# State scans on one Trainium2 core: half of the products with B made token-major and transposed back, half of the products with C on GpSimd

## The chip, the cores and the metric

The kernel runs on one core of a Trainium2 chip. The metric is the device time of one execution in microseconds; the profile is one further execution, recorded by the hardware profiler. The engines of the core are TensorE (PE in the rows; PEld is its weight load), VectorE (DVE), ScalarE (ACT), GpSimd (POOL) and the queue that issues the DMAs (SP). They run side by side and wait for each other by semaphores only.

## What is computed

The whole program is a residual chain of six blocks over 1024 tokens of width 512 (16 sequences of 64). Two of the blocks are state-space layers, and the change touches these alone:

```python
x = x + _L0_xattn_ref(_layernorm(x, axis=-1), ctx_4096, ctx_4096, ...)
x = x + _L0_attn_ref(_layernorm(x, axis=-1), ...)      # 512 channels, 16 states
x = x + _L0_ffn_ref(_layernorm(x, axis=-1), ...)
x = x + _L1_xattn_ref(_layernorm(x, axis=-1), ctx_4096, ...)
x = x + _L1_attn_ref(_layernorm(x, axis=-1), ...)      # 1024 channels, 16 states
x = x + _L1_ffn_ref(_layernorm(x, axis=-1), ...)
```

The recurrence of a state-space layer, for channel d, state n and token t, restarts at each sequence:

```python
dA = jnp.exp(dt[..., None] * A)
dBx = dt[..., None] * B[:, :, None, :] * x[..., None]

def step(h, inp):
    dA_t, dBx_t, C_t = inp
    h = dA_t * h + dBx_t
    y = jnp.einsum('bdn,bn->bd', h, C_t)
    return (h, y)
```

B and C have one value per token and state, shared by all channels; dt and x have one per token and channel.

## The kernel before

Channels lie on the 128 partitions and tokens along the free axis. `scan_states` works on four chunks of 128 channels and on one half of the tokens (`HALF`, 512) at a time. It is called three times: once from `l0_mamba` (names `BS_...`) and twice from `l1_mamba` (`ES_...`, groups 0 and 1). A call has 128 steps, in the order half, state n, chunk c. This text calls the four steps of one n a state; there are 32 of them per call. A step is:

- ScalarE: `dA = exp(A[:, n] * delta)` (L206), into one of two PSUM buffers. The first token of each sequence is left at the zero that a memset put there.
- GpSimd: `dBx = du * B` (L234), where `du = dt * x` and the row of B is broadcast over the partitions by a DMA. There are six buffers (`NS`), and GpSimd waits for the scan six steps back.
- VectorE: the scan `h = dA * h + dBx` along the tokens (L265), then the product `hc = h * C` (L276). In the last chunk (`LASTC`) the scan writes `h_sb` in SBUF, and the product `hcp` is GpSimd's (L225).
- TensorE: adds the product to `acc[:, c]` by a matmul with the identity (L309).

VectorE works in pairs of steps: scan s, scan s+1, then the products of these two. `h` has two buffers, so that a scan never waits for the product right before it. ScalarE waits for the scan two steps back. After the last state of a half VectorE adds the skip term (`finish`, L282), `LAG` steps late, and in `l1_mamba` GpSimd multiplies by the gate (`gated_output`, L215). SP reloads the rows of B and C (ring of `NR` = 4) behind waits for the products that used them.

Each engine takes its instructions strictly in the order in which its block of the code issues them; no scheduler moves anything. Ahead of each call a block computes `delta` and `du` by a softplus on ScalarE (L919 to L923) and two VectorE instructions per chunk (L2216, L2219 in `l1_mamba`), with a barrier between the blocks.

Of the kernel before, what the change touches and what calls it, by code (L numbers as in the profile page):

```python
# [8 lines left out]
ALU = mybir.AluOpType  # L9
# [149 lines left out]
def scan_states(nc, consts, tag, delta, du, A, rows, q0, CN, skip, skip_col, out, gate=None):  # L159

    with ExitStack() as stack:
        r = Region(nc, stack, tag)
        NS, NH, LAG = 6, 4, 3
        LASTC = CN - 1
        acc = r.ps("acc", [P, CN, HALF])
        dA = r.ps("dA", [P, 2, HALF])
        h = r.ps("h", [P, 2, HALF])
        h_sb = r.sb("h_sb", [P, 2, HALF])
        dBx = r.sb("dBx", [P, NS, HALF])
        hc = r.sb("hc", [P, NH, HALF])  # L170
        hcp = r.sb("hcp", [P, 2, HALF])
        cleared, da_ready, dbx_ready = r.sem("cleared"), r.sem("da_ready"), r.sem("dbx_ready")
        h_ready, hc_ready, summed = r.sem("h_ready"), r.sem("hc_ready"), r.sem("summed")
# [4 lines left out]
        on_dve = [s for s, (half, n, c) in enumerate(STEPS) if c != LASTC]  # L178
        nth_dve = {s: k for k, s in enumerate(on_dve)}
        nth_pool = {s: k for k, s in enumerate(s for s in range(len(STEPS)) if s not in nth_dve)}  # L180
# [7 lines left out]
        with nc.Block() as block:  # L188
            @block.sync
            def _(sp):  # L190
                for k in range(2 * N_STATE):
                    q = q0 + k + NR
                    if q < rows.total:
                        sp.wait_ge(dbx_ready, CN * (k + 1))
                        rows.load_b(sp, q)
                        sp.wait_ge(hc_ready, (CN - 1) * (k + 1))
                        sp.wait_ge(hcp_ready, k + 1)
# [12 lines left out]
            @block.gpsimd  # L210
            def _(pool):
# [5 lines left out]

                def times_c(s):
# [3 lines left out]
                    if k >= 2:  # L222
                        pool.wait_ge(summed, s - 2 * CN + 1)
                    pool.wait_ge(rows.c_in[q % NR], 16 * (q // NR + 1))
                    nc.gpsimd.tensor_tensor(hcp[:, k % 2, :], h_sb[:, k % 2, :], rows.C[:, q % NR, :],  # L225
                                            ALU.mult).then_inc(hcp_ready, 1)

                for s, (half, n, c) in enumerate(STEPS):
                    q = ring_q(half, n)
                    if s >= NS:  # L230
                        pool.wait_ge(h_ready, s - NS + 1)
                    if c == 0:
                        pool.wait_ge(rows.b_in[q % NR], 16 * (q // NR + 1))
                    nc.gpsimd.tensor_tensor(dBx[:, s % NS, :], tokens(du, c, half), rows.B[:, q % NR, :],  # L234
                                            ALU.mult).then_inc(dbx_ready, 1)
                    if s - NS + 1 in nth_pool:
                        times_c(s - NS + 1)
                    if gate is not None and s - NS - 2 * LAG in LAST:
                        gated_output(s - NS - 2 * LAG)
                for s in nth_pool:  # L240
                    if s + NS > len(STEPS):
                        times_c(s)
                if gate is not None:
                    for s in LAST:
                        if s + NS + 2 * LAG >= len(STEPS):
                            gated_output(s)

            @block.vector
            def _(dve):
                nc.vector.memset(dA[:, :, :], 0.0).then_inc(cleared, 1)  # L250

# [2244 lines left out]
```

## Time and profile before

| | us |
|---|---|
| median of three runs | 4128.81 (4125.58 to 4133.58) |
| the profiled execution, its own time | 4122.34 |
| its span in the profile | 4120.6 |
| first scan of `l0_mamba` to its last product | 1162.8 to 1365.8 |
| first scan of the two calls of `l1_mamba` to the last product | 3542.5 to 3986.6 |
| busy, whole span: PE / DVE / ACT / POOL | 3570.2 / 2294.5 / 1378.3 / 1416.9 |

A row of the order of time reads: start, length, engine, line and operation, names and shapes, how many instructions were merged (x), and in brackets the idle time ahead and what ended it. Consecutive instructions of one engine can overlap by some hundredths of a microsecond, so the length of a merged row is less than the sum of its parts. A matmul of f32 operands leaves two records of TensorE, a transpose one.

### The profile page before, as it was taken

How to read it: one execution, taken by the hardware profiler on the slowest of the kernel's cores; microseconds unless marked ns; L12 is line 12 of the kernel's file. 1: busy time of each engine (PE TensorE's matmuls, PEld its weight loads, DVE VectorE, ACT ScalarE, POOL GpSimd, SP SyncE). 2: the span in 40 equal slices, each digit the busy share in tenths (PEclk: the TensorE clock that was granted, in tenths of full speed). 3: DMA queues.
4: the chain of work that ended last, by engine and by line, in shares of the span. 5: the costliest groups of instructions: out<-in, count | busy, mean ns of one | idle time of the engine just before them, and what ended most of it. 6: DMA issues, size and time to landing. Idle time of an engine off the chain costs nothing. (4 is left out here: it accounts for less than half of the span.)

```text
span 4120.6 us, 72579 instructions
## 1 busy us (share of the span) xinstructions
PE 3570.2 (87%) x31360; PEld 2375.8 (58%) x31360; DVE 2294.5 (56%) x2669; ACT 1378.3 (33%) x1804; POOL 1416.9 (34%) x913
## 2 busy tenths in 40 slices
PE   5899999998466579999999999999999988565777
PEld 3566666664122456878887777777877645222224
DVE  3666666664289942444444444444444233798972
ACT  1455555555054312222222222222222111544420
POOL 4344444440089311111111111111111012696971
PEclk9999999998779899999999999999999997797899
DMA  6455555551422032111111111111111210221211
GB/s 185 128 139 142 143 143 144 136 134 46 83 77 86 3 148 79 39 46 39 44 33 45 39 40 35 46 39 43 33 46 41 83 51 3 91 80 53 82 44 39
DMA packets 215656, 303.66 MB, mean 74 GB/s; under 512 B 64760, under 2 KB 161208, under 8 KB 213672
## 3 DMA queue, kind: packets, MB, share of 16 engines
q1 hardware_dynamic: 215336, 299.00, 25.2%
q8 instruction: 248, 4.06, 0.4%
q14 instruction: 72, 0.59, 0.0%
HBM read 245.38 MB, written 53.10 MB: 72 GB/s over the span
## 5 line engine op out<-in xcount | busy, mean ns | idle before, releaser
L1445 POOL TENSOR_TENSOR D_ctx_lo<-D_ctx_raw,D_ctx_hi 128x1904 fp32r<-128x1904 f32 x64 | 256.1, 4002 | 1290.1 <-ACT D_ctx_hi L1439 1290.1
L580 DVE TENSOR_REDUCE A_mxc<-A_psX 128x2 f32<-128x768 f32 (+2 forms) x512 | 489.4, 990 | 251.1 <-PE A_psX L610 248.7
L800 ACT ACTIVATE A_probs<-A_psE 128x1024 f32<-128x1024 f32 (+1 forms) x416 | 426.5, 1025 | 312.3 <-PE A_psE L824 306.3
L1463 ACT ACTIVATE D_V<-D_psY 119x384 f32<-119x384 f32 x224 | 110.0, 491 | 842.5 <-PE D_psY L1530 842.5
L1761 ACT ACTIVATE D_probs<-D_psE 119x2048 f32<-119x2048 f32 x112 | 210.6, 1880 | 414.7 <-PE D_psE L1888 414.7
L1479 DVE TENSOR_REDUCE D_mxc<-D_psE 128x4 f32<-128x1904 f32 (+1 forms) x128 | 242.3, 1893 | 190.6 <-PE D_psE L1549 190.3
L234 POOL TENSOR_TENSOR ES_dBx<-E_du,E_Bn 128x512 f32<-128x512 f32 x256 | 317.4, 1279 | 70.9 <-POOLq L49 69.0
L1530 PE MATMUL D_psY<-D_wv_hi,D_ctx_hi 128*119 128x384 f32 (+1 forms) x896 | 314.7, 351 | 16.5 <-DVE D_K_lo L1474 9.0
L1806 DVE TENSOR_TENSOR D_acc<-D_acc,D_probs 119x1024 f32<-119x1024 f32 x96 | 117.7, 1226 | 353.9 <-ACT D_probs L1761 353.9
L1902 PE MATMUL D_psO<-D_probs,D_V 119*32 119x256 f32 (+1 forms) x5376 | 313.3, 381 | 0.0
L1530 PE MATMUL D_psY<-D_wv_hi,D_ctx_lo 128*119 128x384 f32 (+1 forms) x896 | 302.1, 337 | 0.0
L1530 PE MATMUL D_psY<-D_wv_lo,D_ctx_hi 128*119 128x384 f32 (+1 forms) x896 | 301.9, 337 | 0.0
L1520 PE MATMUL D_psY<-D_ctx_hi,D_wk_hi 128*128 128x476 f32 (+1 forms) x768 | 285.8, 372 | 9.9 <-POOL D_ctx_lo L1445 8.3
L1520 PE MATMUL D_psY<-D_ctx_lo,D_wk_hi 128*128 128x476 f32 (+1 forms) x768 | 271.3, 353 | 0.0
L1520 PE MATMUL D_psY<-D_ctx_hi,D_wk_lo 128*128 128x476 f32 (+1 forms) x768 | 269.8, 351 | 0.0
L309 PE MATMUL ES_acc<-ES_hc,all_ident 128*128 128x512 f32 x384 | 208.3, 673 | 64.5 <-DVE ES_hc L276 63.9
L206 ACT ACTIVATE ES_dA<-E_delta,E_A 128x504 f32<-128x504 f32 x256 | 175.2, 685 | 225.5 <-DVE ES_h L265 199.4
L1902 PEld LDWEIGHTS D_psO<-D_probs,D_V 119*32 119x32 f32 (+1 forms) x5376 | 163.2, 110 | 118.3 <-issue 10.6
L265 DVE TENSOR_TENSOR_SCAN ES_h<-ES_dA,ES_dBx 128x512 f32<-128x512 f32 x192 | 229.8, 1233 | 1.6 <-ACT ES_dA L206 1.6
L839 PE MATMUL A_psO<-A_probs,A_V 128*17 128x256 f32 (+1 forms) x3328 | 228.9, 390 | 0.0
L824 PE MATMUL A_psE<-A_Qst,A_Kst 50*128 50x256 f32 (+1 forms) x1664 | 183.8, 299 | 49.2 <-ACT A_probs L800 47.1
L610 PE MATMUL A_psX<-A_Kst,A_Qst 50*128 50x384 f32 (+2 forms) x1024 | 213.4, 413 | 9.3 <-DVE A_mxc L580 5.6
(317 smaller groups left out, 7358.4 us busy)
## 6 DMA issues: line engine op xcount, KB each, us to landing
D_ctx_raw<-in_ctx SPq DMA_DIRECT2D x48, 952.0 KB, 5.3
A_land<-in_ctx SPq DMA_DIRECT2D x32, 768.0 KB, 5.2
A_land<-in_ctx SPq DMA_DIRECT2D x16, 1024.0 KB, 5.6
E_Bn<-bc_scratch SPq DMA_DIRECT2D x64, 256.0 KB, 3.7
E_Cn<-bc_scratch SPq DMA_DIRECT2D x64, 256.0 KB, 3.4
k_scratch<-A_Khl SPq DMA_DIRECT2D x32, 384.0 KB, 5.7
A_Kst<-k_scratch SPq DMA_DIRECT2D x64, 192.0 KB, 3.6
A_land<-in_ctx SPq DMA_DIRECT2D x16, 642.0 KB, 4.4
```

What stands on the lines that cost most here:

```text
L234: nc.gpsimd.tensor_tensor(dBx[:, s % NS, :], tokens(du, c, half), rows.B[:, q % NR, :], ALU.mult).then_inc(dbx_ready, 1)
L265: nc.vector.tensor_tensor_scan(to, dA[:, s % 2, :], dBx[:, s % NS, :], 0.0, ALU.mult, ALU.add).then_inc(h_ready, 1)
L580: nc.vector.tensor_reduce(mxc[:, u % 4, :, u // 4], psX[:, x % 2, :, 0:w], axis=AX_X, op=ALU.max).then_inc(x_free, 1)
L610: last = nc.tensor.matmul(psX[:, x % 2, o, 0:w], Qst[b % 2][rows, pair, P * qt:P * qt + P], Kst[b % 2][rows, pair, k0:k0 + w], start=True, ...
L800: nc.scalar.activation(probs[0:KW[k], n % NPR, :, :].rearrange("p h q -> p (h q)"), psE[0:KW[k], :], ACT.Exp, scale=HD ** -0.5).then_inc(e ...
L839: last = nc.tensor.matmul(psO[32 * h:32 * h + HD + 1, 0:HQ], V[j % 2][0:KW[k], k, HG * g + h, :], probs[0:KW[k], n % NPR, 2 * (h % 2) + h ...
L1445: nc.gpsimd.tensor_tensor(ctx_lo[c][:, :, 0:w], ctx_raw[c][:, :, 0:w], ctx_hi[c][:, :, 0:w].bitcast(F32), ALU.subtract).then_inc(lo_done[c ...
L1479: nc.vector.tensor_reduce(mxc[:, H * a:H * a + H, c], psE[:, :, 0:CH[c][1]], axis=AX_X, op=ALU.max).then_inc(x_free, 1)
L1520: last = nc.tensor.matmul(to[:, 0:w], wk_parts[a][:, d, bass.ts(t, P)], parts[a2][:, d, 0:w], start=(n == 0), stop=(n == len(PASSES) - 1))
L1530: last = nc.tensor.matmul(to[0:KWD[k], 0:H * HD], parts[a][:, d, at], wv_parts[a2][:, d, :], start=(n == 0), stop=(n == len(PASSES) - 1))
L1761: nc.scalar.activation(probs[0:KR, N % NPR, :, :].rearrange("p h q -> p (h q)"), psE[0:KR, :, :].rearrange("p h q -> p (h q)"), ACT.Exp, s ...
L1902: last = nc.tensor.matmul(psO[32 * h:32 * h + 32, t, :], V[0:KWD[k], k, h, bass.ts(t, 32)], probs[0:KWD[k], N % NPR, h, bass.ts(i, NQ)], s ...
```

## The change

With `B_ON_PE = (0, 2)` and `C_ON_POOL = (1, 3)` the chunks of a state are treated in two ways.

- Chunks 0 and 2: the product with B is made by ScalarE with tokens on partitions. There B[:, n] is one value per partition and goes in as the scale of a copy (L231) of `duT`, the transposed `du`: 4 copies of 128x256 per state, each for both chunks and one tile of 128 tokens. TensorE transposes the results back, 4 transposes (L356) per chunk and state, into `dB` in PSUM, and the scan reads them there. Their `dA` is written to SBUF (`dA_sb`, two buffers). The product with C stays on VectorE.
- Chunks 1 and 3: the product with B stays on GpSimd, `dA` has one PSUM buffer in place of two, the scan writes `h_sb` (three buffers), and GpSimd makes the product with C.
- `h` has one buffer, `LAG` is 4.
- The blocks ahead of the scans make `duT` (8 transposes and one VectorE copy for each of the two chunks) and, in `l0_mamba`, the transposed B (`Bt`). In `l1_mamba` the token-major B is `pr`, which is kept longer.
- ScalarE makes the copies of the first two states before its first Exp. After that one copy follows each Exp.
- GpSimd's order is: a product with B for the odd step six odd steps ahead, then the product with C of the odd step whose scan both have waited for.

```diff
+B_ON_PE = (0,2)
+C_ON_POOL = (1,3)
...
-        NS, NH, LAG = 6, 4, 3
-        LASTC = CN - 1
+        NS, NH, NP, LAG = 6, 4, 3, 4
+        TILES = HALF // P
+        NB = len(B_ON_PE)
+        NA = 3 - NB
...
             @block.scalar
             def _(act):
-                act.wait_ge(cleared, 1)
+                def times_b(m, i):
+                    if m >= 2 and i == 0:
+                        act.wait_ge(db_full, NB * (m - 1))
+                    t = TILES * (m // N_STATE) + i
+                    nc.scalar.activation(scaled[:, m % 2, i, :], duT[:, t, :], ACT.Copy,
+                                         scale=b_col(t, m % N_STATE)).then_inc(scaled_ready, 1)
+
+                pieces = [(m, i) for m in range(2 * N_STATE) for i in range(TILES)]
+                ahead = 0
+                for m, i in pieces[:2 * TILES]:
+                    times_b(m, i)
+                    ahead += 1
+                act.wait_ge(cleared, 2)
                 for s, (half, n, c) in enumerate(STEPS):
-                    if s >= 2:
-                        act.wait_ge(h_ready, s - 1)
-                    nc.scalar.activation(dA[:, s % 2, :].rearrange("p (b t) -> p b t", t=S)[:, :, 1:S],
+                    if decay_ago(s) is not None:
+                        act.wait_ge(h_ready, decay_ago(s) + 1)
+                    nc.scalar.activation(decay(s).rearrange("p (b t) -> p b t", t=S)[:, :, 1:S],
                                          tokens(delta, c, half).rearrange("p (b t) -> p b t", t=S)[:, :, 1:S],
                                          ACT.Exp, scale=A[:, c, n:n + 1]).then_inc(da_ready, 1)
+                    for m, i in pieces[ahead:ahead + 1]:
+                        times_b(m, i)
+                        ahead += 1
...
+                multiplied, finished = 0, 0
+                for k, s in enumerate(b_on_pool):
+                    times_b(s)
+                    if k >= NS:
+                        while on_pool[multiplied] <= b_on_pool[k - NS] + 1:
+                            times_c(on_pool[multiplied])
+                            multiplied += 1
+                        if gate is not None and b_on_pool[k - NS] - 2 * LAG in LAST:
+                            gated_output(b_on_pool[k - NS] - 2 * LAG)
...
                     if s in nth_dve:
-                        k = nth_dve[s]
-                        if k >= 2:
-                            dve.wait_ge(hc_ready, k - 1)
-                        to = h[:, k % 2, :]
+                        if nth_dve[s]:
+                            dve.wait_ge(hc_ready, nth_dve[s])
+                        to = h[:, :]
...
             @block.tensor
             def _(pe):
+                def entering(k):
+                    m, j = k // NB, k % NB
+                    pe.wait_ge(scaled_ready, TILES * (m + 1))
+                    if k >= NB:
+                        pe.wait_ge(h_ready, b_on_pe[k - NB] + 1)
+                    for i in range(TILES):
+                        last = nc.tensor.transpose(dB[:, k % NB, bass.ts(i, P)], scaled[:, m % 2, i, bass.ts(j, P)],
+                                                   consts["ident"][:, :])
+                    last.then_inc(db_full, 1)
+
+                for k in range(NB):
+                    entering(k)
                 for s, (half, n, c) in enumerate(STEPS):
+                    if s in nth_pe and nth_pe[s] + NB < len(b_on_pe):
+                        entering(nth_pe[s] + NB)
...
+                                if c - 1 in B_ON_PE:
+                                    k = B_ON_PE.index(c - 1)
+                                    dve.wait_ge(duT_full, k + 1)
+                                    nc.vector.tensor_copy(duT[:, :, bass.ts(k, P)],
+                                                          acc[:, c - 1, :].rearrange("p (t n) -> p t n", n=P)
+                                                          ).then_inc(duT_out, 1)
```

How the instructions stand in the scan of `l0_mamba`, with the semaphores that each waits for. On ScalarE before, from the end of the block ahead into the scan:

```order
L923 ACT_TABLE_LOAD
L923 ACTIVATE B_du<-B_du 128x1024 [waits B_lnd]
...
L206 ACT_TABLE_LOAD
L206 ACTIVATE BS_dA<-B_delta,B_A 128x8x63 [waits BS_cleared]
L206 ACTIVATE BS_dA<-B_delta,B_A 128x8x63
L206 ACTIVATE BS_dA<-B_delta,B_A 128x8x63 [waits BS_h_ready] x126
```

And now, at the same place; `BS_dA` is the decay of an odd chunk, `BS_dA_sb` that of an even one:

```order
L231 ACTIVATE BS_scaled<-B_duT,B_Bt 128x256 x8
L243 ACT_TABLE_LOAD
L243 ACTIVATE BS_dA_sb<-B_delta,B_A 128x8x63 [waits BS_cleared]
...
L243 ACTIVATE BS_dA_sb<-B_delta,B_A 128x8x63 [waits BS_h_ready]
L231 ACTIVATE BS_scaled<-B_duT,B_Bt 128x256 [waits BS_db_full]
L243 ACTIVATE BS_dA<-B_delta,B_A 128x8x63 [waits BS_h_ready]
L231 ACTIVATE BS_scaled<-B_duT,B_Bt 128x256
L243 ACTIVATE BS_dA_sb<-B_delta,B_A 128x8x63 [waits BS_h_ready]
L231 ACTIVATE BS_scaled<-B_duT,B_Bt 128x256
```

Eight copies stand ahead of the table load, and one copy in four, that of a state's first step, waits for TensorE's transposes with the Exp of chunk 1 behind it.

On TensorE before, two states of the same scan:

```order
L309 MATMUL BS_acc<-BS_hc,all_ident 128x512 [waits BS_hc_ready] x3
L309 MATMUL BS_acc<-BS_hcp,all_ident 128x512 [waits BS_hcp_ready]
L309 MATMUL BS_acc<-BS_hc,all_ident 128x512 [waits BS_hc_ready] x3
L309 MATMUL BS_acc<-BS_hcp,all_ident 128x512 [waits BS_hcp_ready]
L309 MATMUL BS_acc<-BS_hc,all_ident 128x512 [waits BS_hc_ready] x3
```

And now, one state:

```order
L356 MATMUL BS_dB<-all_ident,BS_scaled 128x128 [waits BS_h_ready,BS_scaled_ready]
L356 MATMUL BS_dB<-all_ident,BS_scaled 128x128 x3
L373 MATMUL BS_acc<-BS_hc,all_ident 128x512 [waits BS_hc_ready]
L373 MATMUL BS_acc<-BS_hcp,all_ident 128x512 [waits BS_hcp_ready]
L356 MATMUL BS_dB<-all_ident,BS_scaled 128x128 [waits BS_h_ready,BS_scaled_ready]
L356 MATMUL BS_dB<-all_ident,BS_scaled 128x128 x3
L373 MATMUL BS_acc<-BS_hc,all_ident 128x512 [waits BS_hc_ready]
L373 MATMUL BS_acc<-BS_hcp,all_ident 128x512 [waits BS_hcp_ready]
```

The transposes for a scan one state ahead stand in front of the accumulation of each even step, and so behind GpSimd's product of the odd step before it.

On GpSimd before, and now:

```order
L234 TENSOR_TENSOR BS_dBx<-B_du,B_Bn 128x512 [waits B_b_in2,BS_h_ready]
L225 TENSOR_TENSOR BS_hcp<-BS_h_sb,B_Cn 128x512 [waits B_c_in0,BS_h_ready]
L234 TENSOR_TENSOR BS_dBx<-B_du,B_Bn 128x512 [waits BS_h_ready] x3
L234 TENSOR_TENSOR BS_dBx<-B_du,B_Bn 128x512 [waits B_b_in3,BS_h_ready]
L225 TENSOR_TENSOR BS_hcp<-BS_h_sb,B_Cn 128x512 [waits B_c_in1,BS_h_ready]
```

```order
L264 TENSOR_TENSOR BS_dBx<-B_du,B_Bn 128x512 [waits B_b_in1,BS_h_ready]
L274 TENSOR_TENSOR BS_hcp<-BS_h_sb,B_Cn 128x512 [waits B_c_in2,BS_summed,BS_h_ready]
L264 TENSOR_TENSOR BS_dBx<-B_du,B_Bn 128x512 [waits B_b_in1,BS_h_ready]
L274 TENSOR_TENSOR BS_hcp<-BS_h_sb,B_Cn 128x512 [waits B_c_in2,BS_summed,BS_h_ready]
L264 TENSOR_TENSOR BS_dBx<-B_du,B_Bn 128x512 [waits B_b_in2,BS_h_ready]
```

Four products with B to one with C have become one to one, five instructions per state four.

## Rows read from the trace of the kernel before

**Rows 1.** Stretches of one scan: us, busy of each engine, PEclk, DMA share, GB/s
```profile
3650.00:3700.00 50.00, 33.31 (x59) 12.58 (x60) 50.00 (x58) 21.28 (x32) 50.00 (x42) 0.86 0.24 74
```

**Rows 2.** Order of time, VectorE in the steady scan
```profile
3732.77 2.37 DVE L265 TENSOR_TENSOR_SCAN ES_h<-ES_dA,ES_dBx 128x512 f32<-128x512 f32 x2
...
3737.33 1.23 DVE L265 TENSOR_TENSOR_SCAN ES_h_sb<-ES_dA,ES_dBx 128x512 f32<-128x512 f32 x1
...
3738.45 0.70 DVE L276 TENSOR_TENSOR ES_hc<-ES_h,E_Cn 128x512 f32<-128x512 f32 x1
...
3739.03 2.37 DVE L265 TENSOR_TENSOR_SCAN ES_h<-ES_dA,ES_dBx 128x512 f32<-128x512 f32 x2
...
3743.59 1.23 DVE L265 TENSOR_TENSOR_SCAN ES_h_sb<-ES_dA,ES_dBx 128x512 f32<-128x512 f32 x1
```

**Rows 3.** Order of time, GpSimd in the same stretch
```profile
3736.27 3.71 POOL L234 TENSOR_TENSOR ES_dBx<-E_du,E_Bn 128x512 f32<-128x512 f32 x3
...
3744.90 1.27 POOL L225 TENSOR_TENSOR ES_hcp<-ES_h_sb,E_Cn 128x512 f32<-128x512 f32 x1 [3.69 <-DVE ES_h_sb L265]
```

**Rows 4.** Order of time, last chunk of the softplus block, VectorE
```profile
3537.36 1.23 DVE L2216 SCALAR_TENSOR_TENSOR E_delta<-E_delta,E_du 128x1024 f32<-128x1024 f32 x1 [3.20 <-ACT E_du L923]
...
3538.63 1.22 DVE L2219 TENSOR_TENSOR E_du<-E_delta,E_U 128x1024 f32<-128x1024 f32 x1
```

**Rows 5.** Order of time, start of a scan, several engines
```profile
3540.47 1.28 ACT L206 ACT_TABLE_LOAD   x1 [3.13 <-PEq L49]
...
3541.76 1.29 ACT L206 ACTIVATE ES_dA<-E_delta,E_A 128x504 f32<-128x504 f32 x2
...
3542.48 2.35 DVE L265 TENSOR_TENSOR_SCAN ES_h<-ES_dA,ES_dBx 128x512 f32<-128x512 f32 x2 [0.81 <-ACT ES_dA L206]
...
3551.50 1.27 POOL L225 TENSOR_TENSOR ES_hcp<-ES_h_sb,E_Cn 128x512 f32<-128x512 f32 x1
...
3552.82 2.08 PE L309 MATMUL ES_acc<-ES_hcp,all_ident 128*128 128x512 f32 x2 [2.81 <-POOL ES_hcp L225]
```

**Rows 6.** Order of time, TensorE; the third and fourth at the half clock
```profile
3601.82 1.13 PE L309 MATMUL ES_acc<-ES_hcp,all_ident 128*128 128x512 f32 x2 [1.76 <-POOL ES_hcp L225]
...
3602.78 1.88 PE L309 MATMUL ES_acc<-ES_hc,all_ident 128*128 128x512 f32 x4
...
3662.86 2.07 PE L309 MATMUL ES_acc<-ES_hcp,all_ident 128*128 128x512 f32 x2 [3.86 <-POOL ES_hcp L225]
...
3664.73 4.30 PE L309 MATMUL ES_acc<-ES_hc,all_ident 128*128 128x512 f32 x6
...
3669.95 2.74 PE L309 MATMUL ES_acc<-ES_hc,all_ident 128*128 128x512 f32 x6
```

**Rows 7.** Stretches of transposes alone, TensorE: us, busy (x), PEclk, DMA share
```profile
1369.20:1373.00 3.80, 3.68 (x32) 1.00 0.00 0
...
3503.90:3506.00 2.10, 1.91 (x8) 0.50 0.00 0
...
4062.70:4063.70 1.00, 1.00 (x7) 0.50 0.00 0
...
4063.70:4064.70 1.00, 1.00 (x11) 0.95 0.00 0
```

**Rows 8.** One line's instructions: duration ns min/median/max
```profile
L117 PE MATMUL FN_psT<-all_ident,FN_xn x32: 272/273/477, 4060.8 to 4065.7; 128*128 128x128 f32 x32
```

**Rows 9.** Order of time, ScalarE and TensorE in l0_ffn
```profile
1394.16 0.51 ACT L1229 ACTIVATE C_xi<-C_xi,C_rsi 128x256 f32<-128x256 f32 x1 [1.48 <-DVE C_rsi L1157]
...
1399.11 0.69 PE L1281 MATMUL C_psI<-all_ident,C_xi 128*128 128x128 f32 x2 [4.69 <-DVE C_xi L1161]
...
1399.84 0.38 ACT L1236 ACTIVATE C_qiT<-C_psI 128x256 fp32r<-128x256 f32 x1 [2.45 <-PE C_psI L1281]
```

**Rows 10.** Groups by line, ScalarE: busy us, mean ns, idle before
```profile
L206 ACT ACTIVATE ES_dA<-E_delta,E_A 128x504 f32<-128x504 f32 x256 | 175.2, 685 | 225.5 <-DVE ES_h L265 199.4
...
L1761 ACT ACT_TABLE_LOAD x1 | 1.3, 1283 | 3.9 <-PEq L49 3.9
```

More of the change, by code:

```diff
@@ L177, in scan_states, with decay, decay_ago @@
         LAST = {s: (half, c) for s, (half, n, c) in enumerate(STEPS) if n == N_STATE - 1}
-        on_dve = [s for s, (half, n, c) in enumerate(STEPS) if c != LASTC]
-        nth_dve = {s: k for k, s in enumerate(on_dve)}
-        nth_pool = {s: k for k, s in enumerate(s for s in range(len(STEPS)) if s not in nth_dve)}
+        numbers = range(len(STEPS))
+        on_dve = [s for s in numbers if STEPS[s][2] not in C_ON_POOL]
+        on_pool = [s for s in numbers if STEPS[s][2] in C_ON_POOL]
+        b_on_pe = [s for s in numbers if STEPS[s][2] in B_ON_PE]
+        b_on_pool = [s for s in numbers if STEPS[s][2] not in B_ON_PE]
+        nth_dve = {s: k for k, s in enumerate(on_dve)}
+        nth_pool = {s: k for k, s in enumerate(on_pool)}
+        nth_pe = {s: k for k, s in enumerate(b_on_pe)}
+        nth_b = {s: k for k, s in enumerate(b_on_pool)}
+        def decay(s):
+            return dA_sb[:, nth_pe[s] % 2, :] if s in nth_pe else dA[:, nth_b[s] % NA, :]
+        def decay_ago(s):
+            if s in nth_pe:
+                return b_on_pe[nth_pe[s] - 2] if nth_pe[s] >= 2 else None
+            return b_on_pool[nth_b[s] - NA] if nth_b[s] >= NA else None
         def tokens(tile, c, half):
@@ L940, in l0_mamba @@
         du = r.sb("du", [P, CN, TOK])
+        duT = r.sb("duT", [P, NPAIR, len(B_ON_PE) * P])
+        Bt = r.sb("Bt", [P, NPAIR, RN])
         loaded, out_done = r.sem("loaded"), r.sem("out_done")
@@ L976, in _ @@
                                              xpT[0:R, bass.ts(half, 512)], start=True, stop=True).then_inc(z_full, 1)
+                    pe.wait_ge(z_ready, 2)
+                    for t in range(NPAIR):
+                        last = nc.tensor.transpose(ps[:, 2, RN * t:RN * t + RN], xpT[:, bass.ts(t, P)],
+                                                   consts["ident"][0:RN, 0:RN])
+                    last.then_inc(b_full, 1)
+                    for k, c in enumerate(B_ON_PE):
+                        pe.wait_ge(z_ready, CN)
+                        pe.wait_ge(dch, 2 * c + 2)
+                        for t in range(NPAIR):
+                            last = nc.tensor.transpose(ps[:, 4 + 2 * k + t // 4, bass.ts(t % 4, P)],
+                                                       du[:, c, bass.ts(t, P)], consts["ident"][:, :])
+                        last.then_inc(duT_full, 1)
                 @block.vector
@@ L1009, in l0_mamba @@
         yT = delta
-        scan_states(nc, consts, "BS", delta, du, A, rows, 0, CN, XnT, lambda c: Dd[:, c:c + 1], yT)
+        scan_states(nc, consts, "BS", delta, du, duT, lambda t, n: Bt[:, t, R + n:R + n + 1], A, rows, 0, CN, XnT, lambda c: Dd[:, c:c + 1], yT)
         acc = r.ps("acc", [P, CN, TOK])
@@ L2011, in l1_mamba @@
         wdt = r.sb("wdt", [R, DI])
+        duT = r.sb("duT", [P, NPAIR, len(B_ON_PE) * P])
+        pr = r.sb("pr", [P, NPAIR, RN])
         Dcol, dtb, cb = KC + 2, KC + 1, KC
@@ L2199, in _ @@
                                 last.then_inc(z_full, 1)
+                            for k, c in enumerate(B_ON_PE):
+                                pe.wait_ge(z_ready, c + 1)
+                                pe.wait_ge(dch, 2 * c + 2)
+                                for t in range(NPAIR):
+                                    last = nc.tensor.transpose(acc[:, c, bass.ts(t, P)], du[:, c, bass.ts(t, P)],
+                                                               consts["ident"][:, :])
+                                last.then_inc(duT_full, 1)
                         @block.scalar
```

92 lines of the change are left out of this document (54 added, 38 removed).

## The prediction

> **What bounds the kernel now.** I read the busy times by stretch first, then the order of time inside one stretch, and last how the engines follow one another there. In the scans VectorE is busy 50.00 of 50 us, GpSimd 50.00, ScalarE 21.28, TensorE 33.31 [rows 1]. VectorE is what sets the pace: its rows follow each other with no idle time, and one state n of four chunks runs from 3732.77 to 3739.03, 6.26 us [rows 2]. Inside it a scan holds the engine for about 1.13 us to the next start (3737.33 to 3738.45; two have 2.37 and one 1.23) and a product with C for 0.585 (3738.45 to 3739.03): 4 x 1.13 + 3 x 0.585 = 6.27. Independent instructions there overlap: the product that starts at 3738.45 ends at 3739.15, and the next scan has started at 3739.03. GpSimd works just as long but runs ahead: it starts three products with B and one with C in turn; three take 3.71 us, so about 1.23 from start to start [rows 3]. There are 32 such states in each of three scans (one in l0_mamba, two in l1_mamba), 96 in all, about 601 us of the 4122.3 us of the profiled execution. The rest of the kernel is left alone, apart from the few instructions that prepare the scans.
>
> **What VectorE alone would gain.** Two products with C per state are left instead of three, so 0.585 us less. Against that, each even scan now waits for the product right before it (one buffer h). Such a pair of dependent instructions does not overlap: 3537.36 + 1.23 = 3538.59, and the next starts at 3538.63 [rows 4]. That is +0.04 against -0.12, 0.16 us, twice per state. A pair of chunks then takes 1.13 + 1.11 + 0.70 + 0.03 = 2.97 us and a state 5.94 us, 0.32 less than now. That is 31 us over 96 states, if nothing else is late.
>
> The Trainium skill (VectorE: DVE Perf Modes, The DRAIN you can't avoid) says that a semaphore between chained operations costs nothing extra; by it VectorE's own pace would be 5.69 us a state, and the rival of a time below that of now would come out at its lower number. The rows above speak against it in this kernel.
>
> **What is late instead.** ScalarE's queue is where the change adds a wait that matters. Per state it now has four Exp and four scaled copies. At the first copy of each state it waits for TensorE's transposes (db_full), and the Exp of chunk 1, which VectorE needs next, is queued behind it. Call the scan of chunk 1 of state n-1 the start, its end 0. The chain, link by link:
> 1. GpSimd starts 0.08 us after the end of the scan (3743.59 + 1.23 = 3744.82, start 3744.90) [rows 2, 3]. Its next instruction is a product with B, six of its own steps ahead, and only then the product with C of this scan: 1.23 + 1.27 = 2.50 us, so to 2.58.
> 2. TensorE starts 0.05 us later (3551.50 + 1.27 = 3552.77, start 3552.82) [rows 5], at 2.63. It takes this product into acc; from its start to the next instruction 0.96 us at the full clock (3601.82 to 3602.78) [rows 6], to 3.59. The transposes for chunk 2 of the next state stand behind it in TensorE's order, and they can't begin earlier.
> 3. Four transposes. At the full clock 32 took 3.68 us and the shortest single record is 0.27 [rows 7, 8], so they stand 0.11 apart: 3 x 0.11 + 0.27 = 0.60; with a wait ahead I take 0.65, to 4.24.
> 4. ScalarE starts 0.04 us after a transpose ends (1399.11 + 0.69 = 1399.80, start 1399.84) [rows 9], at 4.28. A 128x256 copy with a scale column takes 0.51 us [rows 9], and two instructions in a row overlap by 0.08 there (an Exp has 0.685, two have 1.29) [rows 5, 10], so the Exp behind it starts at 4.71.
> 5. From the start of an Exp to that of its scan are 0.72 us (3541.76 to 3542.48) [rows 5], to 5.43; the scan takes 1.23 [rows 2] and ends at 6.66.
>
> So a state takes about 6.66 us, 0.40 more than now, though VectorE has only 5.94 us of work. It would stand idle about 0.7 us in each state ahead of the scan of chunk 1. The first states are held as well, from the fifth step on. The copies run out two states early, so in each scan some 29 states are held and three go at VectorE's own pace: 3 x (29 x 0.40 - 3 x 0.32) = 35 - 3 = 32 us more.
>
> **TensorE's clock** enters by links 2 and 3. At 1.2 GHz link 2 takes 1.87 us (3662.86 to 3664.73) [rows 6], and transposes are up to 0.24 apart (8 in 1.91 us) [rows 7], so a state whose links fall in such a stretch takes about 1.3 us more (0.9 and 0.4). In the scans now the granted clock averages 0.86 over the stretch of [rows 1], so about a fourth of it is spent at the half. An accumulation keeps TensorE for 0.86 us when it need not wait (six records in 2.74, four in 1.88) [rows 6]. With the change TensorE has 4 x 0.86 + 8 x 0.11 = 4.3 us per state instead of 3.4, and pauses of about 1 us where there are pauses of 1.8 now [rows 6]. I take a tenth of the states hit, 0.13 us each: 12 us. The bounds are none and a fourth, 0 and 31 us.
>
> The granted clock went from 0.50 to 0.95 while nothing but transposes ran [rows 7], so I let them count as work. The Trainium skill (TensorE: Matmul & The Clock Gate, PE-mode transpose) says that the full clock doesn't engage for transposes. By that the pauses between accumulations would matter as if nothing stood in them. The trace disagrees with it here; the rival on the clock below says what it would do.
>
> **Around the scans.** Ahead of the first Exp ScalarE now has eight copies, 7 x 0.43 + 0.51 = 3.5 us, and the table load comes behind them. Before, the load began at once and the first Exp followed it at 3541.76 [rows 5], so nothing hides them: 3 x 3.5 = 10.5 us. VectorE gets two 128x1024 copies out of PSUM to build duT, 1.23 us each by the row of an instruction of that size [rows 4]. The first fits into the pause ahead of a softplus step; the second is the last thing in its block and adds that: 3 x 1.23 = 4 us. The transposes for it are done while ScalarE works on the next chunk. The copy into Bt (128x384, below the 0.70 us of a 128x512 product) lies ahead of a 3.20 us pause [rows 4]. In l1_mamba GpSimd gates the outputs, and four of 128x512 stand at the end of a scan. The early ones are now tied to odd steps alone, so chunks 0 and 2 of the first half move to the end: six in place of four, 2 x 1.23 us in each of two scans, 5 us. SP's loads of the rows of B stand behind its waits for the products with C. A row is asked for some 2.6 us after a state's last scan, lands about 4 us later (3.7 by the profile's list of DMA issues), and is wanted more than a state later, so I give it nothing.
>
> **The sum** against the profiled execution: 4122.3 + 32 + 12 + 10.5 + 4 + 5 = 4186. That execution lies 6.5 us below the median of the runs, 4128.8, so I forecast **4192 us**. With no clock loss and links at their shortest (0.86 for link 2, 0.60 for link 3: 0.23 lower altogether with a tenth of a microsecond in the starts) a state takes 6.43 and the time is about 4128.8 + 12 + 19.5 = 4160. With links a tenth longer (6.8) and a fourth of the states hit it is 4128.8 + 44 + 31 + 19.5 = 4223.
>
> **Rivals.** *The held Exp does not decide* (faster): the chain is shorter than VectorE's 5.94 us, because GpSimd's product with C or TensorE's accumulation does not stand ahead as I read it. Then the time is 4128.8 - 31 + 19.5 = 4117, or 4094 if dependent instructions overlap like the others (4 x 1.13 + 2 x 0.585 = 5.69 a state). It decides if the five links come to less than 6.05 us. For it: VectorE loses real work. Against it: 0.6 us would have to vanish from links that each have a row. 11%, of which 2% for the lower number.
> *The links and the work cancel* (no change): a state of 6.0 to 6.15 us just makes up for the 19.5 us around. 5%.
> *TensorE falls to its lower clock and stays* (much slower): twice its 4.3 us per state are 8.6 and make it the bound, and the time is about 4128.8 + 19.5 + 96 x 2.3 = 4369; with half of the states hit, 96 x 0.65 = 62 on top of the 4180 without any clock loss, about 4242. It needs more time at the half clock than the trace shows, although TensorE gets more to do. 6%, most of it near 4240 to 4280.
> *Copy and Exp exchange tables* (the change does not do what it says): a load takes 1.28 us [rows 5] and two per step would make a state longer than 14 us. In the second attention Exps (L1761) and plain copies (L1463) share ScalarE, and the trace has one load there [rows 10]. 1%.
>
> **Chances.** The held Exp, 4150 to 4235: 77%. Faster 11%, within 0.2% (8 us, about what a measurement of this kernel can tell) 5%, slower by another way 7%. The range 4150 to 4235 holds the forecast's case with the bounds of its links and of the clock; faster 0.11, same 0.05, slower 0.84.
>
> **What would show it.** In the new profile VectorE should be idle some 0.7 us per state ahead of the scan of an odd chunk, released by ScalarE's Exp into dA, and ScalarE's longest wait should be at the scaled copies, for TensorE's dB. Scans of chunk 1 should start 6.6 us apart; products with C on VectorE should be 192 in place of 288. GpSimd should be busy for about 5 of 6.6 us, the granted clock 0.9 or more, and the first scan of a block should begin about 5.5 us after its start in place of 2.0 [rows 5]. If VectorE shows no idle time in the scans, or states are 5.9 us apart, step 4 is wrong; if states take over 7 us, the clock or the order on TensorE was misjudged.

## The result: 1.26% slower, by the chain through ScalarE's queue

The changed kernel takes 4178.41 us (median), the kernel before, on the same chip, 4127.74. The ratio is 1.0126, 95% interval 1.0091 to 1.0162. Forecast were 4192 us, in 4150 to 4235. The profiled execution took 4174.73 us, with a span of 4172.9. The four executions of the changed kernel lie between 4171.83 and 4212.91 us; the slowest had a mean granted clock of 0.907, the others 0.948 to 0.951.

I read the new profile in the order in which the prediction was built. First two stretches of the first scan of l1_mamba, by busy time; the columns are those of [rows 1].

```profile
3570.00:3620.00 50.00, 39.88 (x121) 17.28 (x120) 44.20 (x46) 29.26 (x57) 37.06 (x31) 0.95 0.23 74
3620.00:3670.00 50.00, 38.63 (x122) 16.22 (x120) 45.21 (x47) 32.67 (x64) 37.97 (x31) 1.00 0.27 83
```

VectorE was busy 50.00 of 50 us [rows 1] and is busy 45.21 now. GpSimd fell from 50.00 to 37.97. VectorE's products with C number 192 in place of 288. No engine is full any more, so a chain sets the pace. The granted clock (0.86 in [rows 1]) is 1.00 in the steady part.

The order of time on VectorE, over one state, answers to [rows 2]:

```profile
3640.45 1.22 DVE L316 TENSOR_TENSOR_SCAN ES_h_sb<-ES_dA,ES_dBx 128x512 f32<-128x512 f32 x1 [0.35 <-ACT ES_dA L243]
3641.59 0.67 DVE L326 TENSOR_TENSOR ES_hc<-ES_h,E_Cn 128x512 f32<-128x512 f32 x1
3642.38 1.23 DVE L316 TENSOR_TENSOR_SCAN ES_h<-ES_dA_sb,ES_dB 128x512 f32<-128x512 f32 x1
3643.52 1.20 DVE L316 TENSOR_TENSOR_SCAN ES_h_sb<-ES_dA,ES_dBx 128x512 f32<-128x512 f32 x1
3644.64 0.66 DVE L326 TENSOR_TENSOR ES_hc<-ES_h,E_Cn 128x512 f32<-128x512 f32 x1
3645.43 1.23 DVE L316 TENSOR_TENSOR_SCAN ES_h<-ES_dA_sb,ES_dB 128x512 f32<-128x512 f32 x1
3647.01 1.23 DVE L316 TENSOR_TENSOR_SCAN ES_h_sb<-ES_dA,ES_dBx 128x512 f32<-128x512 f32 x1 [0.35 <-ACT ES_dA L243]
```

One state runs from 3640.45 to 3647.01, 6.56 us, against 6.26 before; 76 of the 93 distances between scans of chunk 1 inside a scan are 6.56 or 6.57 us. The only pause is ahead of the scan of chunk 1, and it is ScalarE's Exp into dA that ends it. The scan of chunk 3 (3643.52) is not held. It is the place that the prediction named. The pause is smaller, 0.35 us in place of 0.7. One reason is that VectorE itself is slower than I had it: between a product and the scan behind it stands a gap (3641.59 + 0.67 = 3642.26, next start 3642.38, so +0.12; 3644.64 + 0.66 = 3645.30 and 3645.43, +0.13). Another is that a held scan loses the 0.12 us by which it would have overlapped the scan ahead of it; that part of the delay is not idle time (3645.43 + 1.23 = 3646.66, next start 3647.01).

The other engines in the same stretch, one line for each link of the chain, GpSimd, TensorE and ScalarE in turn:

```profile
3641.75 1.27 POOL L264 TENSOR_TENSOR ES_dBx<-E_du,E_Bn 128x512 f32<-128x512 f32 x1 [1.02 <-DVE ES_h_sb L316]
3642.99 1.26 POOL L274 TENSOR_TENSOR ES_hcp<-ES_h_sb,E_Cn 128x512 f32<-128x512 f32 x1
...
3644.30 1.13 PE L373 MATMUL ES_acc<-ES_hcp,all_ident 128*128 128x512 f32 x2 [0.87 <-POOL ES_hcp L274]
3645.26 0.60 PE L356 MATMUL ES_dB<-all_ident,ES_scaled 128*128 128x128 f32 x4
...
3645.90 0.51 ACT L231 ACTIVATE ES_scaled<-E_duT,E_pr 128x256 f32<-128x256 f32 x1 [2.44 <-PE ES_dB L356]
3646.32 0.66 ACT L243 ACTIVATE ES_dA<-E_delta,E_A 128x504 f32<-128x504 f32 x1
```

With the scan's end as zero (3640.45 + 1.22 = 3641.67): GpSimd starts at +0.08 (forecast 0.08), its product with C ends at +2.58 (2.58), TensorE starts at +2.63 (2.63) and its transposes at +3.59 (3.59) and ends them at +4.19 (4.24), the copy starts at +4.23 (4.28), the Exp at +4.65 (4.71), the scan at +5.34 (5.43). The end of the scan lies 6.57 us after the first (3647.01 + 1.23; forecast 6.66). The waits by total, over the two scans of l1_mamba, tell the same from the side of each engine:

```profile
ACT ES_scaled L231 <- PE ES_dB L356: 145.6, 58, 3.8
...
POOL ES_dBx L264 <- DVE ES_h_sb L316: 92.8, 110, 2.4
...
DVE ES_h_sb L316 <- ACT ES_dA L243: 23.8, 56, 1.7
```

ScalarE waits 145.6 us for transposes, in 58 waits of mostly 2.44 us, and VectorE 23.8 us in 56 waits for the Exp queued behind. Now the start of a scan, ScalarE and then VectorE, which answers to [rows 5], and the last gates of the kernel on GpSimd:

```profile
3560.37 3.30 ACT L231 ACTIVATE ES_scaled<-E_duT,E_pr 128x256 f32<-128x256 f32 x8 [4.29 <-PEq L49]
3563.69 1.28 ACT L243 ACT_TABLE_LOAD   x1
3564.99 0.71 ACT L243 ACTIVATE ES_dA_sb<-E_delta,E_A 128x504 f32<-128x504 f32 x1
...
3558.52 1.22 DVE L2322 COPY E_duT<-E_z 128x1024 f32<-128x1024 f32 x1
...
3565.73 1.23 DVE L316 TENSOR_TENSOR_SCAN ES_h<-ES_dA_sb,ES_dB 128x512 f32<-128x512 f32 x1 [3.59 <-ACT ES_dA_sb L243]
...
3572.56 1.06 PE L356 MATMUL ES_dB<-all_ident,ES_scaled 128*128 128x128 f32 x4
...
3574.77 1.22 DVE L316 TENSOR_TENSOR_SCAN ES_h_sb<-ES_dA,ES_dBx 128x512 f32<-128x512 f32 x1 [1.71 <-ACT ES_dA L243]
...
4036.26 7.38 POOL L255 TENSOR_TENSOR E_U<-E_U,E_Gt 128x512 f32<-128x512 f32 x6
```

The eight copies stand bare ahead of the table load (3.30 us), the first scan starts 5.4 us after the first copy, and six gates stand at the end. The last row but one shows the first held state: on top of the chain its transposes ran at the half clock (3572.56, four in 1.06 us in place of 0.60), and it waited 1.71 us.

Where the 52.3 us between the two spans came from, by the same instruction in both traces: 5.2 us had gathered ahead of the first transposes of l0_mamba (at 1118.60 before, 1123.75 after), in code that the change does not touch; that is variation between executions and not the change. The preparation of a scan added 4.8 and 4.5 us (l0_mamba, first of l1_mamba), the scan of l0_mamba 9.0 us, and the stretch from the first scan instruction of l1_mamba to the first matmul into E_acc behind the last gates (3542.5 to 3992.9 before, 3565.7 to 4044.4 after) 28.3 us: one more preparation, 4.5, two sets of gates, 5, and so 9.4 for each of two scans. The stretches between gave back 0.3, and what follows the last scan added 0.8. So the scans cost about 28 us and what lies around them about 19.

### The profile page after: what moved, and what is told of

Same layout as the page of the kernel before. It is cut to its first block and busy times, and to the rows that moved or that the text cites. A ratio compares the mean times of both kernels' runs of the same rounds, so it can differ in the third digit from the quotient of the medians.

```text
span 4172.9 us, 74710 instructions
## 1 busy us (share of the span) xinstructions
PE 3667.9 (88%) x32184; PEld 2456.5 (59%) x32184; DVE 2272.3 (54%) x2583; ACT 1512.8 (36%) x2188; POOL 1306.9 (31%) x817
## 5 line engine op out<-in xcount | busy, mean ns | idle before, releaser
L373 PE MATMUL ES_acc<-ES_hcp,all_ident 128*128 128x512 f32 x256 | 144.5, 647 | 82.1 <-POOL ES_hcp L274 82.1
L612 POOL TENSOR_TENSOR A_ctx_lo<-A_land,A_ctx_hi 128x2048 fp32r<-128x2048 f32 (+1 forms) x64 | 212.3, 3317 | 5.1
L264 POOL TENSOR_TENSOR ES_dBx<-E_du,E_Bn 128x512 f32<-128x512 f32 x128 | 162.3, 1271 | 164.0 <-DVE ES_h_sb L316 92.8
L1972 PE MATMUL D_psE<-D_Q_hi,D_K_hi 32*119 32x256 f32 x2688 | 205.8, 293 | 4.7 <-PEq L49 4.7
```

Of the source, the lines that this page charges most:

```text
L612: nc.gpsimd.tensor_tensor(lo, land[:, c % 2, :, 0:w], hi.bitcast(F32), ALU.subtract).then_inc(lo_ready, 1)
L1972: nc.tensor.matmul(psE[0:KR, h, bass.ts(i, NQ)], lhs[rows, t, K0[k]:K0[k] + KR], rhs[rows, t, :], start=(t == 0 and lhs is K_parts[0] and ...
```

## The experiments

**Is the Exp held by its place in the queue?** The smallest edit leaves out the copy behind the very first Exp, so that every later copy comes one Exp further back. The one copy per state that waits now stands behind the Exp of chunk 1. Nothing else changes; the same instructions run.

```diff
-                    for m, i in pieces[ahead:ahead + 1]:
+                    for m, i in pieces[ahead:ahead + (1 if s else 0)]:
```

> One scaled copy is moved: the one that waits for the transposes comes behind the Exp of chunk 1 instead of ahead of it. Theory (a chain from the scan of chunk 1 through GpSimd, TensorE and the held Exp sets a state of 6.57 us, while VectorE alone needs 6.10): the Exp of chunk 1 is no longer held, states take about 6.10 us, VectorE's idle time ahead of the scan of chunk 1 is gone, and the time falls by about 87 x 0.47 = 41 us, to 4137 us. Rival 1 (VectorE's own work and its dependent pairs are the bound, the idle time is a by-product): states stay at 6.57 and the time at 4178. Rival 2 (TensorE's work or its clock is the bound): the same 4178, with VectorE idle in another place, ahead of the scan of chunk 2.

Measured: 4127.81 us, ratio to the kernel before 0.9993 (0.998 to 1.0007), 50.6 us below the changed kernel; the kernel before took 4128.30 us in the same measurement. Of 93 distances 90 are 6.10 us. In the order of time VectorE has no pause left but the gap behind each product, and ScalarE's copy still waits, now with nothing urgent behind it:

```profile
3622.51 1.23 DVE L316 TENSOR_TENSOR_SCAN ES_h<-ES_dA_sb,ES_dB 128x512 f32<-128x512 f32 x1
3623.64 1.20 DVE L316 TENSOR_TENSOR_SCAN ES_h_sb<-ES_dA,ES_dBx 128x512 f32<-128x512 f32 x1
3624.76 0.67 DVE L326 TENSOR_TENSOR ES_hc<-ES_h,E_Cn 128x512 f32<-128x512 f32 x1
3625.55 1.23 DVE L316 TENSOR_TENSOR_SCAN ES_h<-ES_dA_sb,ES_dB 128x512 f32<-128x512 f32 x1
...
3622.98 0.51 ACT L231 ACTIVATE ES_scaled<-E_duT,E_pr 128x256 f32<-128x256 f32 x1 [0.47 <-PE ES_dB L356]
```

Both rivals fall: the work of VectorE and of TensorE is the same as in the changed kernel, and the time is not. From the first scan of chunk 1 to the last scan of chunk 3 l0_mamba takes 194.3 us in place of 208.7, 14.4 less; the two scans of l1_mamba gain 15.3 and 15.1. That is 45 us together; the theory had 41. The rest of the 50.6 lies outside the scans: the two profiled executions differ by 46.8 us, and there the first transposes of l0_mamba came 5.0 us earlier (1118.78 against 1123.75), while other stretches outside the scans were 3 us longer. This run also shows what the change would be worth without the hold: nothing. What 6.10 saves against 6.26 (0.16 x 96 = 15 us) is eaten by the preparation and the gates.

**Is GpSimd's product with C a link of it?** Its product with C comes ahead of the product with B, in place of behind it.

```diff
-                    times_b(s)
                     if k >= NS:
                         while on_pool[multiplied] <= b_on_pool[k - NS] + 1:
                             times_c(on_pool[multiplied])
                             multiplied += 1
+                    times_b(s)
+                    if k >= NS:
```

> GpSimd's order alone is changed: its product with C comes ahead of its product with B. Theory: the chain loses one GpSimd step of 1.24 us, 6.57 - 1.24 = 5.33, which is below VectorE's own 6.10, so states take 6.10 us and the time is that of the late copy, about 4137 us. Rival (GpSimd's product with C is not on the chain; the transposes are late because of TensorE's own work): states stay at 6.57 and the time at 4178.

Measured: 4135.42 us, ratio 1.001 (0.9995 to 1.0025); 85 of 93 distances are 6.10 us. The state is the theory's. That the time is within 2 us of its 4137 is in part luck, for the theory gave the same time to the late copy, which took 4127.81. Some 5 of the 7.6 us between the two are in held states: the first of each scan, 7.6, 6.9 and 7.6 us, and one of 6.58 us behind a gate in each scan of l1_mamba. In the first ones TensorE still ran in part at the low clock; the copy is still ahead of the Exp there, and the shorter chain has no room for TensorE's longer times.

**Are the transposes a link of it?** Each group of four is issued twice.

```diff
-                    for i in range(TILES):
+                    for i in list(range(TILES)) * 2:
```

> Each group of four transposes is issued twice into the same place; the output is the same. Theory: the third link of the chain grows by four steps of 0.11 us, 0.44, so a state goes from 6.57 to 7.0 us and the time to about 4178 + 87 x 0.44 = 4216 us; a chain that ran anywhere else would not feel it. Rival 1 (VectorE's work is the bound, TensorE has slack): no change, 4178. Rival 2 (TensorE's capacity is the bound): a state grows by all eight additional transposes, 0.88 us, and the time is 4255 us.

Measured: 4205.39 us in one execution, 31 above the profiled execution of the changed kernel. 79 distances are 6.97 to 7.01 us, 0.43 more than 6.57. Eight transposes take 1.04 us where four took 0.60, and VectorE's pause ahead of chunk 1 grew from 0.35 to 0.79:

```profile
3633.51 1.04 PE L356 MATMUL ES_dB<-all_ident,ES_scaled 128*128 128x128 f32 x8
...
3632.63 1.22 DVE L316 TENSOR_TENSOR_SCAN ES_h_sb<-ES_dA,ES_dBx 128x512 f32<-128x512 f32 x1 [0.79 <-ACT ES_dA L243]
```

The state grows by the transposes of one chunk, not of two: only those of chunk 2 are on the chain. The capacity of TensorE is out. The total is 7 us below the 38 of the theory, because this execution reached the first transposes of l0_mamba 6.5 us earlier (1117.29 against 1123.75); its scan of l0_mamba took 11.9 us more (220.6 against 208.7) and the two of l1_mamba 10.9 and 11.7, together 34.5.

The same doubling on top of the late copy is the counter-test.

> The late copy (states of 6.10 us, 4128 us) with each group of four transposes issued twice, as in the run that doubled them on the changed kernel and gained 0.43 us per state; the output is the same. Theory: with the Exp no longer held, the transposes are off the path that sets the end, so the same 0.88 us of additional TensorE work per state cost nothing: states stay at 6.10 us, time 4128 us, up to 4133 with the first states of a scan at the low clock. Rival (TensorE's capacity decides in both kernels): states of 6.5 us or more, time 4165 us.

Measured: 4146.41 us in one execution, which by the total alone speaks for neither. The trace settles it: 88 of 93 distances are 6.10 us, and the scan of l0_mamba takes 194.3 us as without the doubling. The additional time had been lost before any changed line ran: the first transposes of l0_mamba stand at 1118.78 with the late copy and at 1137.69 here, in untouched code. One stretch of l0's attention shows it, first of this run and then of the late copy:

```profile
600.00:700.00 100.00, 95.12 (x818) 60.46 (x820) 57.85 (x73) 54.89 (x67) 43.85 (x26) 0.93 0.52 138
```

```profile
600.00:700.00 100.00, 94.81 (x857) 60.40 (x858) 60.49 (x71) 58.69 (x71) 47.75 (x28) 1.00 0.52 141
```

TensorE was granted 0.93 in place of 1.00 there and got 818 matmuls done in place of 857. So 0.88 us more of TensorE's work per state cost 0.43 us where the Exp was held, and nothing where it was not.

**What does the dependent pair cost?** Two buffers h instead of one, paid for in PSUM by one buffer dB instead of two; the late copy and the product with C first are kept.

```diff
-        h = r.ps("h", [P, HALF])
-        dB = r.ps("dB", [P, NB, HALF])
+        h = r.ps("h", [P, 2, HALF])
+        dB = r.ps("dB", [P, HALF])
...
-                        if nth_dve[s]:
-                            dve.wait_ge(hc_ready, nth_dve[s])
-                        to = h[:, :]
+                        if nth_dve[s] >= 2:
+                            dve.wait_ge(hc_ready, nth_dve[s] - 1)
+                        to = h[:, nth_dve[s] % 2, :]
...
-                    if k >= NB:
-                        pe.wait_ge(h_ready, b_on_pe[k - NB] + 1)
+                    if k >= 1:
+                        pe.wait_ge(h_ready, b_on_pe[k - 1] + 1)
```

> The late copy and the product with C first, and besides two buffers for h in place of one, paid for by one buffer for dB in place of two, so that no scan of an even chunk waits for the product right before it. Theory (a dependent pair costs a gap of 0.13 us where independent ones overlap by 0.12, twice per state, 0.5 us with the ends): states fall from 6.10 to about 5.6 to 5.7 us at the full clock, about 40 us below the late copy, near 4095 us; with the one buffer dB the transposes have only some 0.4 us to spare, and at the low clock they are late. Rival (6.10 is what the scans and products cost by themselves, dependent or not): states stay at 6.10, time 4137 us. A third way: the single buffer dB makes the transposes late at any clock, VectorE is idle ahead of the scan of chunk 0 or 2, and the time is above 4137 us.

Measured: 4170.08 us, ratio 1.0089 (1.0066 to 1.0112), states of 6.58 us. The third way came near, but not as I had put it. VectorE's rows, then ScalarE's:

```profile
3641.22 0.67 DVE L327 TENSOR_TENSOR ES_hc<-ES_h,E_Cn 128x512 f32<-128x512 f32 x1
3642.73 1.23 DVE L317 TENSOR_TENSOR_SCAN ES_h<-ES_dA_sb,ES_dB 128x512 f32<-128x512 f32 x1 [0.84 <-ACT ES_dA_sb L243]
3643.86 1.20 DVE L317 TENSOR_TENSOR_SCAN ES_h_sb<-ES_dA,ES_dBx 128x512 f32<-128x512 f32 x1
3644.98 0.67 DVE L327 TENSOR_TENSOR ES_hc<-ES_h,E_Cn 128x512 f32<-128x512 f32 x1
3645.56 1.22 DVE L317 TENSOR_TENSOR_SCAN ES_h<-ES_dA_sb,ES_dB 128x512 f32<-128x512 f32 x1
...
3641.58 0.51 ACT L231 ACTIVATE ES_scaled<-E_duT,E_pr 128x256 f32<-128x256 f32 x1 [2.38 <-PE ES_dB L357]
3641.99 0.70 ACT L243 ACTIVATE ES_dA_sb<-E_delta,E_A 128x504 f32<-128x504 f32 x1
```

The unheld pair does what the theory says: 3642.73 to 3645.56 is 2.83 us where it was 3.05, and the next scan starts 0.09 ahead of the product's end (3644.98 + 0.67 = 3645.65) instead of 0.13 behind it. But the pause is again one ahead of a scan whose Exp stands behind the waiting copy, this time that of chunk 2. With one buffer dB the transposes for chunk 2 can begin only after the scan of chunk 0 of the same state; the copy waits for them, and behind it stands the Exp of chunk 2. Moving it one Exp further puts it ahead of one that is not urgent:

```diff
-                    for m, i in pieces[ahead:ahead + (1 if s else 0)]:
+                    for m, i in pieces[ahead:ahead + (1 if s > 1 else 0)]:
```

> The kernel with two buffers h and one buffer dB, its waiting copy moved one Exp further back (behind the Exp of chunk 2 instead of that of chunk 1). In the run before, ScalarE's copy waited for the transposes into the one dB and the Exp of chunk 2 behind it was late: VectorE idle 0.84 us ahead of that scan, states 6.58 us. Theory (again a held Exp, and VectorE's own pace is 2.83 us per pair when no scan waits for the product right before it): states fall to 5.66 us at the full clock, time about 4170 - 80 = 4090 us, with the first states of each scan slower by up to 1 us each, at the low clock. Rival (the one buffer dB itself makes the transposes late): states stay near 6.5 us, with VectorE idle ahead of the even scans and released by TensorE, time 4165 us.

Measured: 4098.91 us (4091.94 to 4116.9, 9 runs), ratio to the kernel before 0.993 (0.9907 to 0.9952): 0.7% faster than before and 79.5 us below the changed kernel. The kernel before took 4126.73 us in the same measurement. 85 of 93 distances are 5.64 or 5.65 us. VectorE is full again, by the stretch and by the order of time:

```profile
3570.00:3620.00 50.00, 42.77 (x142) 20.63 (x141) 50.00 (x54) 38.16 (x72) 44.55 (x36) 1.00 0.28 93
```

```profile
3640.26 0.67 DVE L327 TENSOR_TENSOR ES_hc<-ES_h,E_Cn 128x512 f32<-128x512 f32 x1
3640.84 1.22 DVE L317 TENSOR_TENSOR_SCAN ES_h<-ES_dA_sb,ES_dB 128x512 f32<-128x512 f32 x1
```

The rival falls: one buffer dB is enough at the full clock. Some 9 us are missing to the 4090 of the theory; the profiled execution, 4094.25, is 4 from it. The first states of each scan take 7 to 7.4 us, and so does the one with the gates.

**What are the terms around the scans worth?** On the late copy, four copies ahead of the first Exp instead of eight, and the gates of even chunks given in time.

```diff
-                for m, i in pieces[:2 * TILES]:
+                for m, i in pieces[:TILES]:
...
-                    for m, i in pieces[ahead:ahead + (1 if s else 0)]:
+                    for m, i in pieces[ahead:max(5 + 2 * s if s < 4 else 0, 8 + s if s > 3 else 0)]:
...
                         if gate is not None and b_on_pool[k - NS] - 2 * LAG in LAST:
+                            gated_output(b_on_pool[k - NS] - 2 * LAG - 1)
                             gated_output(b_on_pool[k - NS] - 2 * LAG)
```

> The late copy, and besides only four scaled copies ahead of the first Exp, with the other four spread over the first three steps, and the gates of the chunks 0 to 3 of the first half all given in time (four at the end of a scan in place of six). It prices two terms of the sum around the scans. Theory: 4 x 0.43 = 1.7 us less per scan ahead of the first Exp, 5 us in three; 2 x 1.23 us less at the end of two scans, 5 us; states stay at 6.10: 4128 - 10 = 4118 us. Rival (the tail is hidden behind other work, and the copies only move to the first states): 4125 to 4128 us.

Measured: 4127.56 us, ratio 0.9997 (0.9974 to 1.0019), no change against the late copy: the rival's numbers. Both terms did shrink where they stood. The copies, and at the end four gates in place of six:

```profile
3551.12 1.70 ACT L231 ACTIVATE ES_scaled<-E_duT,E_pr 128x256 f32<-128x256 f32 x4 [4.29 <-PEq L49]
...
3998.01 4.94 POOL L255 TENSOR_TENSOR E_U<-E_U,E_Gt 128x512 f32<-128x512 f32 x4
...
3671.67 2.52 POOL L255 TENSOR_TENSOR E_U<-E_U,E_Gt 128x512 f32<-128x512 f32 x2
...
3674.69 1.23 DVE L317 TENSOR_TENSOR_SCAN ES_h<-ES_dA_sb,ES_dB 128x512 f32<-128x512 f32 x1 [0.73 <-PE ES_dB L357]
...
3679.44 1.23 DVE L317 TENSOR_TENSOR_SCAN ES_h<-ES_dA_sb,ES_dB 128x512 f32<-128x512 f32 x1 [1.83 <-ACT ES_dA_sb L243]
```

But both came back inside the scan. The second distance of each scan is 7.23 us in place of 6.10, where the late copy alone has no held state; I take the smaller stock of copies for the reason, which was not tested by itself; the transposes there also ran at the half clock, 1.06 us for four. And two gates in a row (3671.67, 2.52 us) delay GpSimd's products. Behind them VectorE has two pauses. The first, 0.73 us (3674.69), is ended by TensorE's transposes: in each scan of l1_mamba the granted clock fell to the half for 3.4 us beside the gates, and four transposes took 1.06 us again. The second, 1.83 us (3679.44), goes the known way, from the late product with C through the transposes and the copy to the Exp. The distances there are 6.70 and 7.80 us in one scan and 8.37 in the other, where 6.10 stood. How much of this the clock alone makes was not separated. So the rival's reason is right for the copies and wrong for the gates: the tail was not hidden, its time moved into the scan.

The same two steps on the kernel with two buffers h (the gates as above):

```diff
-                for m, i in pieces[:2 * TILES]:
+                for m, i in pieces[:TILES]:
...
-                    for m, i in pieces[ahead:ahead + (1 if s > 1 else 0)]:
+                    for m, i in pieces[ahead:max(5 + 2 * s if s < 2 else 0, 7 + s if s > 1 else 0)]:
```

> Both steps together: two buffers h, one buffer dB, the waiting copy behind the Exp of chunk 2, four copies ahead of the first Exp, four gates at the end. Theory: 5.66 us a state and 10 us less around the scans, about 4080 us, 48 us below the kernel before. Rival (one buffer dB is too few): near 4155 us.

Measured: 4098.04 us, ratio 0.9924 (0.9899 to 0.995), the same as without them and not the 4080 of the theory; here the distances with gates are 9.6 and 10.7 us. The best version is the one with two buffers h and the copy behind the Exp of chunk 2, and of the two it is the simpler.

## Why the prediction was right, and where its sizes were off

**The bound before** (VectorE, 6.26 us a state) stands; nothing measured speaks against it.

**VectorE alone, 5.94 us a state: a step that missed.** It measured 6.10 (the late copy, and the unheld pairs at the end of a scan). The term that was mis-sized is the dependent pair. I took +0.04 us from two 128x1024 instructions [rows 4]; between this product and this scan it is +0.12 to +0.13. Twice per state that makes up 0.16. The gain of VectorE alone would have been 15 us in place of 31, and my rival for a faster kernel 4133 in place of 4117; the late copy came to 4127.81. The direction (0.12 of overlap lost, twice) was right, and two buffers h gave it back: 2.83 in place of 3.05 us a pair. The Trainium skill (VectorE: DVE Perf Modes, The DRAIN you can't avoid) says of eight copies in a row that a semaphore behind each costs nothing extra. Here a scan that waited for the product right before it started 0.13 us behind its end, and one that waited for an older product 0.09 ahead of it, 0.22 us a pair; for this product and this scan the trace does not bear the rule out.

**The five links: right, each within 0.05 us.** They made 6.57 in place of 6.66 us a state; I had the last transposes, the overlap of copy and Exp, and the start of the scan each a few hundredths too long. That it is this chain, and not VectorE's or TensorE's work, was shown by the late copy (-0.47 a state), the product with C first (-0.47), and the doubled transposes (+0.43 on the chain, 0 off it). The pause was 0.35 us in place of the 0.7 (6.66 - 5.94 = 0.72) that was forecast: VectorE's own work was 0.16 longer, the chain 0.09 shorter, and 0.12 is the overlap of two scans that a held scan loses and that the forecast had not taken off.

**The held states:** 32 us forecast. The scans took about 28 more, the 4 of the clock among them, so the hold itself made about 24. A held state was 0.31 us longer than before in place of 0.40.

**TensorE's clock, 12 us: mis-sized.** I took a tenth of the states as hit by the half clock. One state per scan was: 7.9, 7.9 and 7.7 us in place of 6.57, 4 us together. The price of one such state, 1.3 us, was right; their number was not. After that the clock stood at 1.00. So the term's lower bound was nearly the truth. One later state in each scan of l1_mamba took 7.37 us at the full clock, where a gate stands ahead of GpSimd's product with C; the forecast had no term for that, and it is 1.6 us in all. The rival that TensorE stays at 1.2 GHz did not come; only the first states of a scan ran at it. The Trainium skill (TensorE: Matmul & The Clock Gate, PE-mode transpose) says that the full clock doesn't engage for transposes; in the scans eight transposes per state among four accumulations went with a granted 1.00, and in [rows 7] the clock rose from 0.50 to 0.95 among transposes alone. What a scan with transposes alone would be granted was not tried.

**Around the scans, 19.5 us: right in size,** about 19 (3.30 us of copies forecast as 3.5, duT's copy 1.22, the gates 7.38 in place of 4.94 us). What I left out is that these terms can't be had back by shifting them: the run with four copies and timely gates gained nothing.

**Tables:** one load per scan, as before; that rival is out. The sum was 13.6 us above the median. By its terms it was further off. The scans with their clock were forecast at 32 + 12 = 44 us and took about 28, which is 16 too many: 8 for the clock and 8 for the hold. The terms around the scans were right within 1 us. That the profiled execution (4174.73) lies only 11 below the 4186 summed up for it is partly luck, because 5.2 us of the measured difference of the two profiled executions are not the change at all.

## What to carry to other kernels

When an engine gets work that waits for another engine, list what stands behind the waiting instruction in its queue, and put the wait ahead of the one that has most time; here the place of one waiting copy was worth 45 us in the scans and 50.6 between the medians, with not one instruction more or less. A change that relieves a full engine should be summed against the whole chain that follows the relief, not against the engine's new busy time. And where a resource is freed and another shortened (h against dB in PSUM), try the exchange the other way round before giving up: with the waiting copy in the right place and GpSimd's product with C first, two buffers h took the state from 6.10 to 5.65 us, and the kernel from the time of before to 0.7% below it.

## What the runs showed that I had not expected

- The scan of a chunk that waits for the product right before it starts 0.12 to 0.13 us behind its end. One that waits for an older one starts 0.09 ahead of it. The 0.04 us between two 128x1024 instructions [rows 4] was not a stand-in for it.
- TensorE got more to do and its granted clock went up, not down: 1.00 (2.4 GHz throughout) in the steady stretch, where the one of before had 0.86 [rows 1]. In each scan of the changed kernel it rose after the first states and stayed up. Why was not tested.
- Executions differ in stretches that no edit touches: the first transposes of l0_mamba stood between 1117.29 and 1137.69 us in the profiled executions, with nothing changed ahead of them. For the latest of them the trace shows stretches at a lower granted clock. For an effect of 10 us the distance between two instructions inside the changed stretch says more than the total.
